# Opening rearranged: ScalarE rounds the gate weights, the first two B rows travel alone, and the order of the work at both ends is drawn anew

**Profile.** The page is one execution under the profiler, slowest core; times in us unless marked ns, Lnnn a source line. Parts: engine busy times, 40 slices in busy tenths (PEclk is TensorE's granted clock), DMA queues, the critical chain, the costliest instruction groups (busy, mean ns, idle before and its releaser), DMA issues. The chain is left out here.

```text
span 639.5 us, 10666 instructions
## 1 busy us (share of the span) xinstructions
PE 577.0 (90%) x3570; PEld 461.4 (72%) x3570; DVE 581.5 (91%) x1087; ACT 517.1 (81%) x765; POOL 559.6 (88%) x393
## 2 busy tenths in 40 slices
PE   7594867899998999999999999999999988899896
PEld 5263853677776886787777786788678777788795
DVE  5799999999999999999999999999999999985543
ACT  4685788698998999889988999889988897874552
POOL 1399989899899999999999999999999999975444
PEclk9898798799999999999999999999999999999899
DMA  8692740355004810185014810292005800100000
GB/s 217 245 392 70 297 162 17 136 197 199 17 5 165 330 67 18 70 297 197 18 65 179 298 39 3 95 359 111 3 0 214 350 2 1 33 2 1 18 2 16
DMA packets 28438, 78.41 MB, mean 123 GB/s; under 512 B 4160, under 2 KB 19680, under 8 KB 20192
## 3 DMA queue, kind: packets, MB, share of 16 engines
q1 hardware_dynamic: 24688, 75.90, 32.5%
q10 hardware_dynamic: 3696, 1.84, 1.0%
HBM read 75.11 MB, written 2.62 MB: 122 GB/s over the span
## 5 line engine op out<-in xcount | busy, mean ns | idle before, releaser
L395 POOL TENSOR_TENSOR hb<-u,b_all 128x1024 f32<-128x1024 f32 x128 | 302.8, 2373 | 20.7 <-DMA b_all<-bc_dram 11.7
L840 DVE TENSOR_TENSOR_SCAN s_ps<-s_ps,hb 128x512 f32<-128x512 f32 x184 | 221.6, 1219 | 7.2 <-ACT s_ps L568 6.6
L568 ACT ACTIVATE s_ps<-dt,a_neg 128x512 f32<-128x512 f32 x256 | 169.2, 685 | 32.5 <-DVE hb L847 22.4
L500 ACT ACT_TABLE_LOAD x136 | 174.5, 1283 | 3.2 <-PEq L1445 0.7
L1167 PE MATMUL y_ps<-ident,hb 128*128 128x128 f32 x1024 | 145.7, 278 | 10.6 <-DVE hb L847 7.0
L1167 PEld LDWEIGHTS y_ps<-ident,hb 128*128 128x128 f32 x1024 | 121.8, 144 | 32.0 <-issue 10.2
L409 POOL TENSOR_TENSOR act<-act,w_feat 128x512 f32<-128x512 f32 (+1 forms) x99 | 114.8, 1163 | 21.8 <-DVE act L919 16.5
L847 DVE TENSOR_TENSOR hb<-s_ps,c_all 128x512 f32<-128x512 f32 x184 | 122.5, 677 | 1.0 <-DVE s_ps L840 0.5
L621 ACT ACTIVATE silu_g<-g_ps 128x512 f32<-128x512 f32 (+3 forms) x126 | 69.3, 550 | 52.4 <-PE g_ps L1212 48.5
L919 DVE TENSOR_TENSOR act<-silu_g,u_ps 128x512 f32<-128x512 f32 (+3 forms) x126 | 77.9, 618 | 23.1 <-PE u_ps L1212 16.2
L402 POOL TENSOR_TENSOR hb<-hb,c_all 128x512 f32<-128x512 f32 x72 | 92.4, 1285 | 0.7 <-DVE hb L840 0.7
(11 more groups left out here) (165 smaller groups left out, 817.2 us busy)
## 6 DMA issues: line engine op xcount, KB each, us to landing
b_all<-bc_dram SPq DMA_DIRECT2D x32, 1024.0 KB, 7.4
c_all<-bc_dram SPq DMA_DIRECT2D x32, 1024.0 KB, 5.7
x<-in_L_attn_x_dram SPq DMA_DIRECT2D x8, 256.0 KB, 3.0
xln<-in_L_attn_x_dram ACTq DMA_DIRECT2D x7, 256.0 KB, 2.9
out_dram<-y_out SPq DMA_DIRECT2D x7, 256.0 KB, 5.7
c_all<-in_L_ffn_wg_dram SPq DMA_DIRECT2D x1, 704.0 KB, 6.8
c_all<-in_L_ffn_wu_dram SPq DMA_DIRECT2D x1, 704.0 KB, 5.6
w_down<-in_L_ffn_wd_dram SPq DMA_DIRECT2D x1, 704.0 KB, 14.9
```

The lines of the kernel that those rows point to most:

```text
L395: G.tensor_tensor(hb[:, n % SLOTS:n % SLOTS + 2], u[:, h].unsqueeze(1).broadcast_to([P, 2, L]), b_all[:, s:s + 2], ALU.mult).then_inc(bu_r ...
L500: A.preload_act_table_set(name)
L568: A.activation(s_ps[:, n % BANKS], dt[:, h], ACT.Exp, scale=a_neg[:, h, s:s + 1]).then_inc(dA_ready, 1)
L840: V.tensor_tensor_scan(h_of, s_ps[:, n % BANKS], hb[:, n % SLOTS], 0.0, ALU.mult, ALU.add).then_inc(scan_done, 1)
```

**Starting point.**

| | before |
|---|---|
| time, median of 3 | 641.6 us (641.16 to 642.96) |
| profiled execution | 641.29 us, span 639.5 us |
| PE busy | 577.0 us (90%) |
| DVE busy | 581.5 us (91%) |
| POOL busy | 559.6 us (88%) |
| ACT busy | 517.1 us (81%), of it 174.5 us in 136 table loads |

**Task.**

```python
def attn(x):                                   # x: (8, 512, 128)
    xi, z = split(x @ W_in, 2)                 # 256 channels each
    xc = silu(causal_conv(xi, conv_w, 4 taps) + conv_b)
    dt_r, B, C = split(xc @ W_x, [64, 80])     # 64, 16 and 16 rows
    dt = softplus(dt_r @ W_dt + b_dt)
    A = -exp(A_log)                            # (256, 16)
    h = exp(dt * A) * h_previous + dt * B * xc # 256 channels x 16 states, over 512 steps
    y = (sum over states of h * C + xc * D) * silu(z)
    return y @ W_out

def ffn(x):                                    # 8 routed experts of 176, top 2, shared 352
    w = top2 of softmax(x @ gate_w.T), rescaled
    routed = sum_e w[e] * ((silu(x @ wg[e]) * (x @ wu[e])) @ wd[e])
    return routed + (silu(x @ swg) * (x @ swu)) @ swd

x = x + layernorm(attn(layernorm(x)))
x = x + layernorm(ffn(layernorm(x)))
```

**Change tried.** It moves and reorders; no arithmetic is added. The roundings of the gate weights go from VectorE to ScalarE, which takes them before the first convolution's silu. ScalarE's `decay_rates` moves behind the first two softplus. The second half's dt projection of batch 0 gets a PSUM bank of its own. The first two B rows of batch 0 are loaded by themselves ahead of the other two. The x loads of batches 2 to 7 move from ScalarE's queue to SyncE's, where each stands in line and waits for the transposes of the batch before (`xnT_ps`). All opening and closing lists are drawn anew, and in the iteration some neighbours change places.

```diff
+        opening_home = {("xi", 1): "g", ("z", 0): "u", ("z", 1): "g", ("dt", 1): "s2"}
...
+            def load_x(b):
+                if b:
+                    sp.wait_ge(xnT_ps, b)
+                    sp.wait_ge(xln_loaded, 16 * b)
+                sp.dma_start(xln[:], tokens(x[b])).then_inc(xln_loaded, 16)
...
+            def first_b():
+                sp.wait_ge(bc_stored, 16)
+                sp.dma_start(b_all[:, 0:2].rearrange("p s l -> p (s l)"),
+                             bc_dram[0, 0:2, :].rearrange("s l -> (s l)").unsqueeze(0)
+                             .broadcast_to([P, 2 * L])).then_inc(first_b_loaded, 16)
...
 # SyncE, opening
-                load_xres(0); load_xres(1); store_bc(0); load_b(0, 0); load_c(0, 0); load_b(0, 1)
-                load_c(0, 1); load_b(0, 2); late_weights(); load_c(0, 2); load_b(0, 3)
+                load_xres(0); load_xres(1); store_bc(0); first_b(); load_b(0, 0); load_x(2); load_c(0, 0)
+                load_b(0, 1); load_c(0, 1); load_b(0, 2); late_weights(); load_c(0, 2); load_b(0, 3)
...
 # GpSimd, opening
-                scales_x(0); scales_x(1); bu(0, 0); bu(0, 1); bu(0, 2); times_c(0, 1); bu(0, 3); bu(0, 4)
-                bu(0, 5); make_u(0, 1); times_c(0, 5); bu(0, 6); bu(0, 7); times_c(0, 9); bu(0, 8); bu(0, 9)
+                scales_x(0); scales_x(1); bu(0, 0); bu(0, 1); make_u(0, 1); bu(0, 2); bu(0, 3); times_c(0, 1)
+                bu(0, 4); bu(0, 5); scales_x(2); bu(0, 6); times_c(0, 5); bu(0, 7); bu(0, 8); times_c(0, 9)
...
 # ScalarE
+            def round_gate():
+                acte.wait_ge(gate_loaded, 16 * RAW)
+                A.copy(s_gate_hi[:], s_gate).then_inc(gate_hi_ready, 1)
+                A.copy(w_gate_hi[:], w_gate.rearrange("p (m j) -> p j m", j=ROUTED)).then_inc(gate_hi_ready, 1)
...
-                normalize_x(0); take_xnT(0); decay_rates(); silu_conv(0, 0); silu_conv(0, 1); silu_z(0, 0)
-                take_xproj(0); silu_z(0, 1); step_size(0, 0); normalize_x(1); step_size(0, 1); discount(0, 0)
-                discount(0, 1); take_xnT(1); discount(0, 2); discount(0, 3); discount(0, 4); silu_conv(1, 0)
+                normalize_x(0); take_xnT(0); round_gate(); silu_conv(0, 0); silu_conv(0, 1); silu_z(0, 0)
+                load_softplus(); take_xproj(0); step_size(0, 0); step_size(0, 1); decay_rates(); discount(0, 0)
+                discount(0, 1); normalize_x(1); discount(0, 2); take_xnT(1); discount(0, 3); discount(0, 4)
+                silu_z(0, 1); silu_conv(1, 0); discount(0, 5); discount(0, 6); discount(0, 7); discount(0, 8)
...
 # VectorE, opening
-                stats_x(0); weave_taps(); round_gate(); skip_diagonals(); stats_x(1); round_up()
-                rest_of_gate(); rest_of_up(); make_u(0, 0); scan(0, 0); times_c(0, 0); scan(0, 1); scan(0, 2)
-                scan(0, 3); times_c(0, 2); scan(0, 4); times_c(0, 3); times_c(0, 4); scan(0, 5); scan(0, 6)
+                stats_x(0); weave_taps(); rest_of_gate(); skip_diagonals(); stats_x(1)
+                round_up(); rest_of_up(); make_u(0, 0); scan(0, 0); scan(0, 1); times_c(0, 0)
+                scan(0, 2); scan(0, 3); times_c(0, 2); scan(0, 4); times_c(0, 3); times_c(0, 4); scan(0, 5)
...
 # TensorE, opening
-                project_dt(0, 0); project_z(0, 1); project_dt(0, 1); transpose_xn(1); project_xi(1, 0)
-                start_y(0, 0); sum_unit(0, 0); project_xi(1, 1); sum_unit(0, 2); sum_unit(0, 3)
+                project_dt(0, 0); project_dt(0, 1); project_z(0, 1); transpose_xn(1); project_xi(1, 0)
+                project_xi(1, 1); start_y(0, 0); sum_unit(0, 0); sum_unit(0, 2); sum_unit(0, 3)
...
 # TensorE, closing: transpose_y(8, 1) and project_out(8) stand ahead of tile 13 of batch 6,
 # transpose_x1(8) and logits(8) ahead of tile 10 of batch 7, each a few tiles earlier than before
-                gate_tile(6, 12); transpose_y(7, 1); up_tile(6, 11); project_out(7); up_tile(6, 12)
-                gate_tile(6, 13); down(6, 8); up_tile(6, 13); down(6, 9); down(6, 10); down(6, 11)
-                down(6, 12); down(6, 13); transpose_x1(7); transpose_y(8, 1); logits(7); gate_tile(7, 0)
+                sum_unit(7, 30); gate_tile(6, 10); sum_unit(7, 31); up_tile(6, 10); transpose_y(7, 1)
+                gate_tile(6, 11); transpose_y(8, 1); project_out(7); down(6, 8); up_tile(6, 11); down(6, 9)
+                gate_tile(6, 12); down(6, 10); up_tile(6, 12); gate_tile(6, 13); project_out(8); down(6, 11)
+                up_tile(6, 13); transpose_x1(7); down(6, 12); logits(7); gate_tile(7, 0); down(6, 13)
```

More of the change, by code:

```diff
@@ L160, in home @@
                 return second_half[stage]
-            if i == 0 and (stage, h) in (("xi", 1), ("z", 0), ("z", 1)):
-                return "g" if stage == "xi" else "u"
+            if i == 0 and (stage, h) in opening_home:
+                return opening_home[stage, h]
             return whole.get(stage, "misc")
@@ L242, in gated, with u_done @@
             return NH * i + h + 1 if i < NB else NH * NB + 1
+        def u_done(n):
+            return (u_ready, n) if n else (first_u_ready, 1)
         def on_pool(k):
@@ L388, in bu @@
                 if s == 0:
-                    pool.wait_ge(u_ready, NH * b + h + 1)
-                if s % GS == 0:
+                    pool.wait_ge(*u_done(NH * b + h))
+                if b + pair == 0:
+                    pool.wait_ge(first_b_loaded, 16)
+                elif s % GS == 0 or (b, pair) == (0, 1):
                     pool.wait_ge(b_loaded[s // GS], 16 * (b + 1))
@@ L417, in opening @@
[L417 to L421, removed]
@@ new lines, in opening @@
+                make_u(2, 1); weigh(0, 7); bu(2, 6); weigh(0, 8); scales_x1(1); times_c(2, 9); bu(2, 7)
+                weigh(0, 9); bu(2, 8); bu(2, 9); weigh(0, 10); bu(2, 10); times_c(2, 13); weigh(0, 11)
+                times_c(2, 17); weigh(0, 12); bu(2, 11); weigh(0, 13); times_c(2, 21); bu(2, 12); scales_f(0)
+                bu(2, 13); times_c(2, 23); bu(2, 14); times_c(2, 25); bu(2, 15); make_u(3, 0); weigh(1, 3)
+                bu(3, 0); weigh(1, 4); times_c(2, 29); bu(3, 1); bu(3, 2); weigh(1, 5)
@@ L438, in iteration @@
                 scales_o(nxt)
+                times_c(ahead, 5)
                 bu(ahead, 5)
-                times_c(ahead, 5)
+                weigh(cur, 9)
                 bu(ahead, 6)
-                weigh(cur, 9)
                 make_u(ahead, 1)
@@ new lines, in opening @@
+                take_xproj(1); normalize_x(2); discount(0, 18); discount(0, 19); discount(0, 20)
+                discount(0, 21); step_size(1, 0); discount(0, 22); discount(0, 23); take_yT(0, 0)
+                discount(0, 24); discount(0, 25); discount(0, 26); discount(0, 27); silu_z(1, 0)
+                discount(0, 28); discount(0, 29); discount(0, 30); discount(0, 31); step_size(1, 1)
+                discount(1, 0); discount(1, 1); discount(1, 2); discount(1, 3); silu_z(1, 1); take_yT(0, 1)
@@ new lines, in opening @@
+                discount(1, 4); discount(1, 5); normalize_x(3); take_xnT(2); normalize_o(0); discount(1, 6)
+                discount(1, 7); discount(1, 8); discount(1, 9); silu_conv(2, 0); discount(1, 10)
+                discount(1, 11); discount(1, 12); normalize_x1(0); discount(1, 13); take_x1T(0)
+                discount(1, 14); discount(1, 15); discount(1, 16); silu_conv(2, 1); silu_tile(0, 0)
+                discount(1, 17); discount(1, 18); take_xproj(2); discount(1, 19); discount(1, 20)
@@ new lines, in opening @@
+                router_exp(0); silu_tile(0, 1); silu_tile(0, 2); discount(1, 21); discount(1, 22)
+                discount(1, 23); step_size(2, 0); discount(1, 24); take_yT(1, 0); discount(1, 25)
+                discount(1, 26); take_w_feat(0); discount(1, 27); discount(1, 28); silu_tile(0, 3)
+                silu_z(2, 0); silu_tile(0, 4); discount(1, 29); discount(1, 30); discount(1, 31)
+                discount(2, 0); silu_tile(0, 5); step_size(2, 1); discount(2, 1); discount(2, 2)
+                discount(2, 3); discount(2, 4); silu_tile(0, 6); silu_z(2, 1); silu_tile(0, 7); discount(2, 5)
@@ new lines, in opening @@
+                take_yT(1, 1); discount(2, 6); take_xnT(3); discount(2, 7); discount(2, 8); silu_tile(0, 8)
+                normalize_o(1); silu_tile(0, 9); discount(2, 9); discount(2, 10); discount(2, 11)
+                discount(2, 12); silu_conv(3, 0); silu_tile(0, 10); normalize_x1(1); discount(2, 13)
+                discount(2, 14); discount(2, 15); discount(2, 16); silu_tile(0, 11); silu_conv(3, 1)
+                silu_tile(0, 12); discount(2, 17); discount(2, 18); take_xproj(3); discount(2, 19)
@@ new lines, in opening @@
+                discount(2, 20); silu_tile(0, 13); discount(2, 21); take_x1T(1); discount(2, 22)
+                discount(2, 23); discount(2, 24); router_exp(1); silu_tile(1, 0); silu_tile(1, 1)
+                silu_z(3, 0); silu_tile(1, 2); take_yT(2, 0); normalize_f(0); silu_tile(1, 3); discount(2, 25)
```

(122 more changed lines are left out.)

323 lines of the change are left out of this document (99 added, 224 removed).

**Estimate beforehand.** It took VectorE, with hardly any idle time, to carry the opening's gain or loss through the middle, and TensorE to limit the closing. Sum: 641.6 + 1.8 - 1.5 - 2.5 = 639.4 us, range 635.5 to 644.5.

**After the run.** About level: a run takes 0.48% more time than it did.

| | before | changed |
|---|---|---|
| median of 13 runs | 642.91 us | 644.38 us |
| profiled execution, span | 641.29 us, 639.5 us | 643.73 us, 641.9 us |
| DVE busy | 581.5 us | 579.9 us |
| PE busy | 577.0 us | 573.2 us |

The ratio is 1.0048, with a 95% interval of 1.0034 to 1.0063, so the change costs about 3 us (2.2 to 4.1). The two medians lie 1.5 us apart and the two means 2.7 us. The engines have no more to do; they wait more.

A forecast was written before the change was run, and what follows sets the result against it.

The forecast's parts named there:

- a new wait in SyncE's queue: Opening: batch 2's x load, waiting for batch 1's transposes, delays the first C load from 22.83 to near 29.3; 1.8 us lost.
- the new lists in the middle: Between 100 and 150 us: VectorE is idle for 3.4 us, of which the new order was given 1.5 us.
- the closing: From 540 to 580 us: TensorE lacks 2.9 us, VectorE 4.3; drawing the ninth item's work forward was given 2.5 us.
- part is regained ... I carry 1.8 us lost: Opening, after the fifth scan moves from 35.76 to near 39: GpSimd already has its second u, so 1.8 us lost.
- the start: Opening on VectorE: u ready near 25 us and the first scan near 27.3 instead of 29.87, 2.5 us earlier.
- The prediction's own case for a slower kernel: Opening and lists: late B and C loads hold GpSimd back the full 3.3 us, new lists give nothing; 645 us.

**Why the prediction was wrong.**

The prediction was 639.4 us, 0.3% faster; measured was a ratio of 1.0048, slower by about 3 us. It summed three terms: 1.8 us lost by a new wait in SyncE's queue, 1.5 us won by the new lists in the middle, 2.5 us won in the closing.

**Main cause.** The kernel is slower because SyncE's in-order queue now has an x load that must wait for TensorE ahead of the first C load and of the B rows of units 4 to 7. It stood 6.1 us, and VectorE, which runs almost without a gap from the first scan on, then waited 3.43 us for C and 1.46 us for GpSimd, which had waited for B. With that load alone issued later, the changed kernel went from 1.0048 to 0.9983 of the time before, about 4 us. With that wait alone put into the kernel before, it took 645.0 us beside 641.2, a ratio of 1.0054.

**Where it was right.** It saw this wait and placed it nearly to the row: C gone at 29.3 us (29.55), landed at 34 (the product starts at 34.50), the next B rows at 36.5 (37.03), the fifth scan near 39 (39.49).

**The step that failed first: "part is regained ... I carry 1.8 us lost".** After a delay of 3.3 us at the fifth scan (3.7 measured) it took 1.5 us off because GpSimd had its second `u` already. Next to nothing was regained. In the kernel before with the wait alone the delay was 4.3 us at the fifth scan and 4.3 us at batch 3. With GpSimd's new order, the two kernels that have TensorE's sums first and differ only in the place of the x load are 5.0 us apart at the fifth scan and 5.2 us at batch 3; the changed kernel and the one with the load alone moved are 4.1 and 3.6 us apart. In every trace what was lost by batch 3 stayed lost to within 0.2 us up to batch 6. From 300 to 430 us VectorE (third after the length; the kernel before) is busy 128.70 of 130 us. With 1% of idle time it has nothing to pay a delay back with:

```profile
300.00:430.00 130.00, 126.08 (x779) 99.94 (x780) 128.70 (x241) 117.73 (x175) 127.99 (x86) 1.00 0.35 125
```

**The step that failed second: 1.5 us from the new lists between 100 and 150 us.** The idle time in that stretch did shrink, from 3.4 to 50 - 48.30 = 1.7 us, but the new opening lists had lost more ahead of it: between 60 and 100 us VectorE's idle time went from 1.2 to 4.5 us. TensorE takes its list in order, and two entries stood in it too early: batch 2's transposes, whose input came late (6.8 us of wait), and a z projection, whose PSUM bank came free late (3.6 us), while sums of batch 0 lay behind them. VectorE then waited 3.7 us in all for those sums before it could gate y. In the Trainium skill, page "TensorE: Matmul & The Clock Gate", section "The mechanism", it stands that matmuls run strictly in program order; by that rule, a ready sum can't pass a waiting transpose, and the trace agrees: the product for the next sum was there at 59.87 us, the transposes ran at 61.90 and the sum at 63.24. With the load repaired and the two entries put behind the sums as well, the kernel took 637.13 us, a ratio of 0.9934, from 0.9983 with the load alone repaired. With the two entries alone moved, the load left in place, the ratio was 1.0011. So the new opening lost 6 us at batch 3 by these two causes. With both removed it is level with the old one there (221.0 against 221.4 us), not ahead by the 2.5 us that the prediction had for the start.

**The start was sized too well.** `u` came at 24.37 + 0.68 = 25.05 us, as forecast, but the first scan came only 1.14 us earlier and not 2.5, as GpSimd's product began at 26.28 and not at 25. It had to wait for the two B rows: 512 KB issued at 22.07 us, against 1 MB issued at 22.44 and used at 27.31 before.

```profile
22.44 0.35 SPq L295 DMA_DIRECT2D b_all<-bc_dram  x1
22.07 0.35 SPq L304 DMA_DIRECT2D b_all<-bc_dram  x1
```

From issue to use that is 4.2 us against 4.9. Halving the rows saved 0.7 us.

**The closing was near in size, but what gives the gain is open.** 2.5 us were forecast. With the new opening, the new iteration and closing brought the ratio from 1.0099 to 1.0048, 3.3 us. With the old opening they brought it to 0.9966, 2.2 us, of which the trace shows 0.7 at batch 3 already and only 0.5 from batch 6 to the end. From batch 6 to the end the changed kernel is 3.7 us shorter than the one before. How much is order and how much is TensorE's granted clock in the last 130 us (0.98 and 0.99 in the changed kernel, 0.95 and 0.96 with the old opening) no run separates.

**The sum as it should have been.** By the traces, the changed kernel lost 3.7 us by the fifth scan (forecast 3.3, carried as 1.8) and 2.5 more by batch 3 (forecast a gain of 1.5), and won 3.7 in the end (forecast 2.5): 2.4 us lost, as the two spans say (641.9 and 639.5). By the times, the new opening with the old iteration and closing is at 1.0099, some 6 us lost; the new rest with the old opening at 0.9966, some 2 us won. Together they make 1.0065, and 1.0048 was measured, within the intervals. The prediction's own case for a slower kernel, 645 us, had the wait held through but took nothing for the lists; it came near the measured time by luck, as the loss in TensorE's list and the gain in the closing nearly cancel.

**What to carry to other kernels.**

A load that has to wait for a late event must not be put ahead of loads with a near user in an in-order queue: its cost is the delay of everything behind it, and it doesn't show as DMA time. The same holds in TensorE's list, where an entry whose input or bank is late holds up sums that others need. In this kernel, whose busiest engine is 99% busy in the middle, a delay of the opening was still there at the start of batch 6 to within 0.2 us. In such a kernel carry it whole in the sum.

**What the runs showed of the hardware.**

- ScalarE's rounding of the gate weights took 2.69 us for 1,408 columns (10.86 to 13.55 us), as long as on VectorE before (2.65 us), though the 352 shared columns took 0.48 us. In the Trainium skill, page "ScalarE: Activation LUTs", section "What ACT_TABLE_LOAD costs", an ACTIVATE with immediate scale and bias takes 186 ns and 0.833 ns a column. The trace of this copy agrees for the 352 columns (an estimate by that page is 479 ns) and not for the 1,408 (estimate 1,359 ns). VectorE shows the same in the kernel before: 0.34 us for the 352 columns, 2.65 us for the 1,408. These are read with a step of 11 elements, which may be the reason, but no run isolates it.

```profile
10.47 0.48 ACT L563 CAST s_gate_hi<-c_all 128x352 fp32r<-128x352 f32 x1 [0.96 <-DMA c_all<-in_L_ffn_swg_dram]
10.86 2.69 ACT L564 CAST w_gate_hi<-c_all 128x1408 fp32r<-128x1408 f32 x1
```

- TensorE stood from 55.1 to 61.9 us in the changed kernel. The granted clock was 0.50 from 56.9 to 67.2 us, the lower of its two levels (1.2 and 2.4 GHz), and the three sums after the wait took 1.06 us each instead of 0.60. This is no cost of the change that a run shows: the kernel before has a longer stretch at 0.50, from 57.95 to 71.6 us, after waits of TensorE of 0.7 to 1.3 us. The rows are two of the changed kernel and one of the kernel before.

```profile
56.93:67.17 10.24, 5.27 (x23) 4.94 (x24) 9.86 (x12) 7.68 (x13) 9.18 (x6) 0.50 0.33 117
68.00:72.00 4.00, 3.21 (x28) 2.97 (x28) 2.51 (x5) 2.67 (x3) 4.00 (x3) 1.00 0.01 4
...
57.95:71.60 13.65, 7.53 (x35) 6.83 (x33) 12.74 (x15) 9.05 (x13) 12.43 (x8) 0.50 0.60 198
```
